# Gated cross-attention block on one core: x kept in SBUF, own banks for the output projection and the FFN, projections two groups ahead of scores

### What is the reference?

```python
def layernorm(x):                       # over the last axis, eps 1e-5, no affine part
    return (x - mean(x)) / sqrt(var(x) + 1e-5)

def xattn(query, key, value):           # B 32, L 128, 256 features
    q = (query @ wq.T + bq)             # key and value likewise, with wk, bk and wv, bv
    # the (32, 128) rows are taken by the reference as they come: 16 heads of 16 features
    scores = einsum('bhid,bhjd->bhij', q, k) / sqrt(16)   # q.reshape(B, L, 16, 16), so that
    weights = softmax(scores, axis=-1)                    # 'h' is the token and i, j are heads
    out = einsum('bhij,bhjd->bhid', weights, v).reshape(B, L, 256)
    return out @ wo.T + bo

def ffn(x, weight):                     # ternary weight
    scale = max(mean(abs(weight)), 1e-5)
    w = clip(round(weight / scale), -1, 1)
    return x @ (w * scale).T

x = x + tanh(g_xattn) * xattn(layernorm(x), ctx, ctx)
x = x + tanh(g_ffn) * ffn(layernorm(x), W_ffn)
```

### Which lines change?

- x stays in SBUF from its load to the store of the result, in 26 slots of x_all; LayerNorm reads it, bo is added in place, then the two residuals. The second load (x_res), the tiles x1 and y and their buffers go. The result is stored from x_all.
- The tokens of a group are ordered differently within q, k, v and the attention's output, so that the output rows come in the order of x.
- The output projection has the bank p_out and the FFN the bank p_ffn. For that, p_turn and p_x1t share the bank p_tx.
- Scores come 13 steps after the first LayerNorm (9 before), values 14 (10), the output projection 19 (15), the FFN 20 (17), in the same step as the transposes ahead of it, and at its end. There are 52 steps in place of 50, and one more on VectorE for the last result. On TensorE the step's order is scores, values, turn of x and ctx, transposes of x1n, output projection, projections and turn of the probabilities, FFN. Scores and values were adjacent before as well.
- The reads of q, k, v and of the attention's output stand in other places of SyncE's step. x is loaded four steps ahead (two before).
- The start: the weights come one by one, over the queues of SyncE and ScalarE, and are turned in steps 1, 4 and 7; zero-fills are divided over GpSimd, ScalarE and VectorE, and the first turns of x use two banks in alternation.

```diff
-LAG = dict(ln1=0, turn=1, project=5, score=9, value=10, out=15, x1t=16, ffn=17, store=18)
-CHUNKS = ((0, 1), (2,), (3, 4), (5,))
+LAG = dict(ln1=0, turn=1, project=5, score=13, value=14, out=19, x1t=20, ffn=20)
+CHUNKS = ((0, 1), (2, 3), (4,), (5,))
+AHEAD = 4
+C_AHEAD = 2
+SLOTS = 26
...
+        x_all = sb("x_all", [P, SLOTS, D])
         c_in = sb("c_in", [P, 4, D])
-        x_res = sb("x_res", [P, 4, D])
         xn = sb("xn", [P, 2, D])
-        x1 = sb("x1", [P, 4, D])
         x1n = sb("x1n", [P, 2, D])
-        y = sb("y", [P, 2, D])
...
-        p_turn = ps("p_turn")
+        p_tx = ps("p_tx")
         p_value = ps("p_value")
-        p_x1t = ps("p_x1t")
-        p_of = ps("p_of")
-        w_loaded = sem("w_loaded")
-        w_loaded2 = sem("w_loaded2")
+        p_out = ps("p_out")
+        p_ffn = ps("p_ffn")
+        p_turn, p_x1t = p_tx[:, 0:256], p_tx[:, 256:512]
...
+        w_loaded = sems("w_loaded", 5)
...
+        def begun(s, stage):
+            return max(0, min(NT, s - LAG[stage] + 1))
...
             def load_x(t):
-                if t >= 4:
-                    sp.wait_ge(xn_ready, t - 3)
-                sp.dma_start(x_in[:, t % 4, :], x[t, :, :]).then_inc(x_loaded[t % 4], 16)
+                if t >= 8:
+                    sp.wait_ge(xn_ready, t - 7)
+                if t >= SLOTS:
+                    sp.wait_ge(y_stored[(t - SLOTS) % 4], 16 * ((t - SLOTS) // 4 + 1))
+                sp.dma_start(x_all[:, t % SLOTS, :], x[t, :, :]).then_inc(x_loaded[t % 8], 16)
...
-            def load_res(o):
-                if o >= 4:
-                    sp.wait_ge(x1_ready, o - 3)
-                sp.dma_start(x_res[:, o % 4, :], out_rows(x, o)).then_inc(res_loaded[o % 4], 16)
...
+            def store(f):
+                sp.wait_ge(y_ready, f + 1)
+                sp.dma_start(out[f, :, :], x_all[:, f % SLOTS, :]).then_inc(y_stored[f % 4], 16)
             def step(s):
+                a = s - LAG["value"]
+                if a >= GROUP and a % GROUP == 0 and a // GROUP <= NG:
+                    read_attn(a // GROUP - 1)
+                if AHEAD <= s + AHEAD < NT:
+                    load_x(s + AHEAD)
+                if AHEAD <= s + C_AHEAD < NT:
+                    load_c(s + C_AHEAD)
+                if s == 1:
+                    load_gates()
+                    load_weight(3)
+                    load_weight(4)
+                f = at(s - 1, "ffn")
+                if f is not None:
+                    store(f)
                 n = s - LAG["project"]
-                if n >= 0 and n % GROUP == 1 and n // GROUP < NG:
+                if n >= 0 and n % GROUP == 3 and n // GROUP < NG:
                     read_q(n // GROUP)
-                if n >= 0 and n % GROUP == 3 and n // GROUP < NG:
                     read_k(n // GROUP)
                 if n >= GROUP and n % GROUP == 0 and n // GROUP <= NG:
                     read_v(n // GROUP - 1)
-                a = s - LAG["value"]
-                if a >= GROUP and a % GROUP == 0 and a // GROUP <= NG:
-                    read_attn(a // GROUP - 1)
-                if 2 <= s + 2 < NT:
-                    load_x(s + 2)
-                    load_c(s + 2)
-                o = s + 2 - LAG["out"]
-                if 0 <= o < NT:
-                    load_res(o)
-                o = at(s, "store")
-                if o is not None:
-                    sp.wait_ge(y_ready, o + 1)
-                    sp.dma_start(out_rows(out, o), y[:, o % 2, :]).then_inc(y_stored[o % 2], 16)
                 if 0 <= a < NT and a % GROUP == GROUP - 1:
                     write_attn(a // GROUP)
             load_x(0)
-            load_c(0)
-            load_weights(range(3), w_loaded)
+            load_weight(0)
             load_x(1)
-            load_c(1)
+            load_x(2)
+            load_c(2)
+            load_x(3)
+            load_c(3)
             load_biases()
-            load_gates()
             for s in range(STEPS + 1):
-                if s == 1:
-                    load_weights((3, 4), w_loaded2)
                 step(s)
-            for i in range(2):
-                sp.wait_ge(y_stored[i], 16 * (NT // 2))
+            for i in range(4):
+                sp.wait_ge(y_stored[i], 16 * (NT // 4))
...
+            pool.memset(q_z[:, 0, :, :, :], 0.0).then_inc(q_zeroed, 1)
...
                     pool.wait_ge(bo_ready, 1)
-                pool.wait_ge(res_loaded[o % 4], 16 * (o // 4 + 1))
-                nc.gpsimd.tensor_tensor(x_res[:, o % 4, :], x_res[:, o % 4, :], bo_gated[:, :], ALU.add
...
-                if s in (1, 4):
-                    pool.memset(q_z[:, s // 4, :, :, :], 0.0).then_inc(q_zeroed, 1)
-                if s in (2, 5):
-                    pool.memset(k_z[:, s // 4, 0:2, :, :], 0.0).then_inc(k_zeroed, 1)
-                if s in (3, 6):
-                    pool.memset(k_z[:, s // 4, 2:4, :, :], 0.0).then_inc(k_zeroed, 1)
+                pool.wait_ge(xn_ready, o + 1)
+                nc.gpsimd.tensor_tensor(x_all[:, o % SLOTS, :], x_all[:, o % SLOTS, :], bo_gated[:, :], ALU.add
+                                        ).then_inc(bias_added, 1)
...
-                o = s + 1 - LAG["out"]
+                    layer_norm(ln2_chain, x_all[:, o % SLOTS, :], x1n[:, o % 2, :], 2 + o % 2, o).then_inc(x1n_ready, 1)
+                o = s + 2 - LAG["out"]
                 if 0 <= o < NT:
                     add_bias(o)
-                fill(s)
+                if s == LAG["project"] + 1:
+                    pool.memset(k_z[:, 0, 2:4, :, :], 0.0).then_inc(k_zeroed[0], 1)
+                if s == LAG["project"] + 3:
+                    pool.memset(q_z[:, 1, :, :, :], 0.0).then_inc(q_zeroed, 1)
+                if s == LAG["project"] + 5:
+                    pool.memset(k_z[:, 1, 0:2, :, :], 0.0).then_inc(k_zeroed[1], 1)
             for s in range(STEPS):
                 step(s)
...
-                src = p_proj[i % 2][:, :]
-                to = nat[:, c, :]
+                src, to = p_proj[i % 2][:, :], nat[:, c, :]
                 if c < 2 * KC:
-                    src = src.rearrange("p (h a r) -> p h a r", h=8, a=2)
-                    to = to.rearrange("p (a h r) -> p h a r", a=2, h=8)
+                    src = src.rearrange("p (q h y) -> p h q y", q=SQ, h=8)
+                    to = to.rearrange("p (h q y) -> p h q y", q=SQ, h=8)
+                else:
+                    src = src.rearrange("p (w h y) -> p h w y", w=8, h=8)
+                    to = to.rearrange("p (h w y) -> p h w y", w=8, h=8)
                 act.activation(to, src, ACT.Identity, bias=bias_col[:, c:c + 1]).then_inc(nat_ready, 1)
+                write_chunk(g, c)
...
+                if s == 1:
+                    weight_hi(0)
+                if s == 4:
+                    weight_hi(1)
+                    weight_hi(2)
+                o = at(s, "x1t")
+                if o is not None:
+                    act.wait_ge(x1_turned, o + 1)
+                    if o >= 2:
+                        act.wait_ge(ffn_done, o - 1)
+                    act.activation(x1_t[:, o % 2, 0, :], p_x1t, ACT.Copy).then_inc(x1_hi, 1)
                 n = at(s, "project")
                 chunks = () if n is None else CHUNKS[n % GROUP]
...
-                if s == 3:
+                if s == 7:
                     weights_of()
+                if s == 11:
+                    fill_k(1, 1)
+            load_c(0)
+            load_weight(1)
+            load_c(1)
+            load_weight(2)
+            act.wait_ge(dve_const, 1)
+            fill_k(0, 0)
             for s in range(STEPS):
                 step(s)
...
+                f = at(s - 1, "ffn")
+                if f is not None:
+                    dve.wait_ge(ffn_done, f + 1)
+                    dve.scalar_tensor_tensor(out=x_all[:, f % SLOTS, :], in0=p_ffn[:, 0:D], scalar=scal[:, 4:5],
+                                             in1=x_all[:, f % SLOTS, :], op0=ALU.mult, op1=ALU.add).then_inc(y_ready, 1)
+                t = at(s, "ln1")
+                if t is not None:
+                    dve.wait_ge(x_loaded[t % 8], 16 * (t // 8 + 1))
+                    if t >= 2:
+                        dve.wait_ge(xn_ready, t - 1)
+                    dve.bn_stats(stats[:, t % 2, :], x_all[:, t % SLOTS, :]).then_inc(stats1, 1)
+                    dve.wait_ge(stats1, t + 1)
+                    dve.bn_aggr(mv[:, t % 2, :], stats[:, t % 2, :]).then_inc(mv1, 1)
                 e = at(s, "score")
...
-                t = at(s, "ln1")
-                if t is not None:
-                    dve.wait_ge(x_loaded[t % 4], 16 * (t // 4 + 1))
-                    if t >= 2:
-                        dve.wait_ge(xn_ready, t - 1)
-                    dve.bn_stats(stats[:, t % 2, :], x_in[:, t % 4, :]).then_inc(stats1, 1)
...
-                if t is not None:
-                    dve.wait_ge(stats1, t + 1)
-                    dve.bn_aggr(mv[:, t % 2, :], stats[:, t % 2, :]).then_inc(mv1, 1)
...
```

(186 more changed lines are left out.)

126 lines of the change are left out of this document (44 added, 82 removed).

### Where does the old version spend its time?

The page is one execution under the profiler, slowest core; times in us unless marked ns, Lnnn a source line. Parts: engine busy times, 40 slices in busy tenths (PEclk is TensorE's granted clock), DMA queues, the critical chain, the costliest instruction groups (busy, mean ns, idle before and its releaser), DMA issues. The chain is left out here.

```text
span 300.2 us, 7639 instructions
## 1 busy us (share of the span) xinstructions
PE 236.8 (79%) x2870; PEld 192.2 (64%) x2870; DVE 173.6 (58%) x448; ACT 94.3 (31%) x184; POOL 137.1 (46%) x304
## 2 busy tenths in 40 slices
PE   2256573984986999989999969998999699885672
PEld 2245353773864887878778758777787477763542
DVE  1537851443561867666766745766657257874541
ACT  2322330452332444434443322343432232320110
POOL 3485840422252566455555545555343035356451
PEclk9855888998897999999999998999999899999576
DMA  6621678386787698877977797679566856516111
GB/s 175 179 87 31 150 193 210 82 208 179 217 192 216 151 264 212 217 220 201 258 213 212 200 247 207 174 220 239 146 183 179 206 140 208 157 56 198 48 35 52
DMA packets 93668, 52.28 MB, mean 174 GB/s; under 512 B 71744, under 2 KB 89536, under 8 KB 93632
## 3 DMA queue, kind: packets, MB, share of 16 engines
q1 hardware_dynamic: 43712, 39.21, 45.2%
q10 hardware_dynamic: 49920, 12.59, 19.0%
HBM read 30.81 MB, written 20.97 MB: 172 GB/s over the span
## 5 line engine op out<-in xcount | busy, mean ns | idle before, releaser
L336 POOL TENSOR_SCALAR ln_c<-mv 128x1 f32<-128x1 f32 x64 | 14.5, 227 | 137.8 <-DVE mv L583 76.9
L423 ACT ACTIVATE nat<-p_proj,bias_col 128x512 f32<-128x512 f32 x48 | 33.1, 690 | 58.9 <-PE p_proj L685 58.1
L724 PE MATMUL p_of<-wo_t,attn_in 128*128 128x256 f32 x128 | 36.8, 413 | 13.1 <-DMA attn_in<-scratch_attn 10.4
L634 PE MATMUL p_score<-k_z,q_z 128*32 128x64 f32 x1024 | 37.0, 297 | 10.5 <-issue 10.5
L433 ACT ACTIVATE xc_t<-p_tr 128x512 fp32r<-128x512 f32 x32 | 19.1, 597 | 81.4 <-PE p_tr L707 81.4
L634 PEld LDWEIGHTS p_score<-k_z,q_z 128*32 128x32 f32 x1024 | 28.8, 144 | 16.5 <-issue 13.7
L338 POOL TENSOR_TENSOR ln_c<-ln_c,neg_half 128x1 f32<-128x1 f32 x64 | 36.3, 568 | 5.3
L664 PE MATMUL p_value<-v_z,probs_t 128*32 128x68 f32 x1024 | 36.2, 294 | 1.6 <-ACT probs_t L448 1.6
L576 DVE SCALAR_TENSOR_TENSOR x<-p_of,gates_t,x_res 128x256 f32<-128x256 f32 x32 | 15.5, 484 | 36.4 <-PE p_of L724 30.5
L448 ACT ACTIVATE probs_t<-p_turn,half_bias 128x256 f32<-128x256 f32 x64 | 26.9, 471 | 26.9 <-ACT nat L423 14.3
L724 PEld LDWEIGHTS p_of<-wo_t,attn_in 128*128 128x128 f32 x128 | 23.2, 202 | 17.9 <-DMA attn_in<-scratch_attn 12.1
(11 more groups left out here) (74 smaller groups left out, 361.9 us busy)
## 6 DMA issues: line engine op xcount, KB each, us to landing
x_in<-in_x SPq DMA_DIRECT2D x32, 128.0 KB, 3.1
c_in<-in_ctx SPq DMA_DIRECT2D x32, 128.0 KB, 3.0
scratch_q<-nat ACTq DMA_DIRECT2D x16, 256.0 KB, 3.8
q_z<-scratch_q SPq DMA_DIRECT2D x16, 256.0 KB, 4.0
scratch_k<-nat ACTq DMA_DIRECT2D x16, 256.0 KB, 3.8
scratch_v<-nat ACTq DMA_DIRECT2D x16, 256.0 KB, 3.2
k_z<-scratch_k SPq DMA_DIRECT2D x64, 64.0 KB, 2.3
v_z<-scratch_v SPq DMA_DIRECT2D x32, 128.0 KB, 2.7
```

Of the source, the lines that this page charges most:

```text
L423: act.activation(to, src, ACT.Identity, bias=bias_col[:, c:c + 1]).then_inc(nat_ready, 1)
L634: last = pe.matmul(cols[32 * sq:32 * sq + 32, s2, sl, :, :], q_z[:, g % 2, :, :, :].rearrange("p a i r -> p (a i) r")[:, :, r], k_z[:, g % ...
L724: last = pe.matmul(p_of[:, 0:D], attn_in[:, o // SQ % 2, kc, o % SQ * P:o % SQ * P + P], wo_t[:, kc * D:(kc + 1) * D], start=(kc == 0), st ...
```

### How long did it take before?

| What | Value |
|---|---|
| Time, median of 3 runs | 297.01 us (296.98 to 301.36) |
| Profiled execution: its own time, its span | 301.96 us, 300.2 us |
| Mean granted TensorE clock in it | 0.912 of full speed |
| TensorE matmul busy (PE) | 236.8 us, 79% of the span |
| VectorE, ScalarE, GpSimd busy | 173.6 us, 94.3 us, 137.1 us |
| DMA traffic | 52.28 MB, 93,668 packets |

### What was expected?

TensorE was taken to bound the middle and latency the ends. From 297 us, 28 us of waits go (attn_in, own banks, scores, start) and 12 us return at the end: 281 us, range 270 to 293.

### Did it help?

The kernel now needs 5.4% less time.

| | Before | After |
|---|---|---|
| Median | 298.15 us (4 runs) | 282.55 us (4 runs, 280.6 to 283.98) |
| Ratio after to before | | 0.9456, 95% interval 0.9357 to 0.9556 |
| Span of the profiled execution | 300.2 us | 278.9 us |
| TensorE busy, idle | 236.8 us, 63.4 us | 231.7 us, 47.2 us |
| Mean granted clock | 0.912 | 0.941 |

The change makes the kernel 15.6 us faster, 5.4%. The two profiled spans differ by more, 21.3 us, as the profiled executions took 301.96 and 280.6 us: 16.2 us less idle time on TensorE and 5.1 us less busy time for the same work.

The account below looks back on a forecast made before the run.

Parts of the forecast that it names:

- TensorE sets the middle, latency the ends: Whole kernel: TensorE busy 37.80 of 40 us at 190 to 230 us; 8.20 of first 25 us, 14.21 of last 25.
- Start, 7 us forecast: First transposes' 21.8 us wait for GpSimd's xn loses about 7: two weight queues, x four steps ahead, fewer GpSimd fills.
- Work unchanged, so that only waits move the time: Whole kernel: TensorE's work stays nearly as it is, 236.75 us busy, so time moves only by what it waits.
- First scores, 6 us forecast: Scores at the head: their 10.5 us in 4 waits lose about 6, as q and k have a group more to land.
- attn_in, 8 us forecast: Out projection's wait, 10.4 us, falls to about 2: read issued ahead, attn turned earlier on VectorE, x_res loads gone.
- Own banks, 7 us forecast: FFN's wait for VectorE's x, 10.1 us in 20 waits, falls to about 3 with separate out and FFN banks.
- Given back, 12 us forecast: End: out, LayerNorm, transposes in series behind the previous tile's transposes, about 1.5 us in some eight steps, costing 12 us.
- x kept in SBUF: Out projection: dropping the x_res loads, 128 KB a step, is one reason the attn_in wait falls to about 2 us.
- The strongest way to the other side: Head: q, k, v transfers crowd it, steps stretch to DMA's pace, tail grows, ending at 305 us; slower given 0.08.

### Why was the prediction right, and where its terms were off?

The forecast was 281 us, with 28 us of waits of TensorE gone and 12 us given back in a longer tail; 282.55 us was measured, from 298.15 us. The main cause of the gain is that neither the start nor the first scores of a group hold up TensorE as they did: from the first to the last scores it now stands idle 12.4 of 189.1 us, after 22.2 of 213.6 us, with four steps' work moved into a head that is not longer (48.7 us after 49.8 us). Two runs show it: with the old start alone put back the kernel took 291.37 us (0.9674 of the kernel before, against 0.9456 and 0.9504 for the whole change), and with the scores four steps earlier again, alone, 291.95 us (0.9726). Taken singly they cost 1.7 to 2.2% and 2.2 to 2.7%, added up 3.9 to 4.9%, where the whole change is 5.0 to 5.4%; both undone at once was not tried.

Point by point:

- **TensorE sets the middle, latency the ends: right.** After the change it is busy 39.29 of 40 us between 150 and 190 us, and 22.58 of the 41.1 us after the last scores.
- **Start, 7 us forecast: right, as the wait on GpSimd's xn.** That wait fell by 7.4 us, from 21.8 to 14.4. The start alone is worth 5 to 6.5 us by the ratios and 6.8 to 10.0 us by the profiled spans, for all its parts together; they were not tried one by one. The longest wait of the old start came by a chain through VectorE's queue: VectorE waits for a weight needed later, and the statistics of the next tile stand behind. This agrees with the Trainium skill, "DVE: scalar operands, raw-bit mode, write accounting and state across instructions", section "Flops that outlive an instruction", which calls VectorE's queue one in-order queue; the trace shows 3.86 us of waiting there, inside a wait of 7.93 us on TensorE.
- **Work unchanged, so that only waits move the time: this step failed.** TensorE's busy time for the same matmuls fell by 5.1 us between the profiles, from 236.75 to 231.73 us, and was 232.51 us when the changed kernel was profiled again. It fell in the projections, 80.5 us in place of 85.9 us; the other matmuls together stayed the same within 0.4 us. The granted clock of the first 25 us went from 0.74 to 1.00 and that of the middle from 0.96 to 0.99. What gave it back is open: neither the old start alone (232.97 us) nor the scores four steps earlier alone (233.45 us) brings 236.75 us back.
- **First scores, 6 us forecast: direction right, the size too small.** The wait for q and k went from 10.5 us to nothing, and with the scores four steps earlier again it is 22.0 us in 8 waits, one for each group. The forecast read all four of the earlier waits as part of the head; they stand at 49.8, 74.9, 130.0 and 158.0 us, and the first two hold 9.8 of the 10.5 us.
- **attn_in, 8 us forecast: 7.2 us less waiting, the cause not isolated.** The wait fell from 10.4 to 3.2 us. The forecast named three reasons, of which one can be struck: with the second load of x put back as traffic the wait was 3.0 us, against 3.5 us without. Whether the read's place in SyncE's queue or the earlier transposition on VectorE does it was not tried. With the scores four steps earlier it was 0, while the scores waited 22.0 us; so the waits for q and k and for attn_in may be in part the same delay, seen at two places, which was not tested.
- **Own banks, 7 us forecast: the mis-sized term of the sum.** The wait of 10.1 us did go, but with the output projection and the FFN alone put back into one bank the kernel took 288.47 us, ratio 0.9563 (0.9468 to 0.9658), 2 to 3 us and within the noise. With the shared bank the FFN waits 4.3 us for it, and 4.3 us of the wait for x1n vanish, so that TensorE's idle time is 48.9 us, against 47.2 and 49.6 us with two banks. The profiled span is 4.3 to 7.5 us longer, of which 5.0 to 5.8 us are busy time, most of that at a lower clock in the tail: after the last scores 26.52 us at 0.61, against 22.58 us at 0.73 and 22.98 us at 0.72. The Trainium skill, "PSUM — Partial Sum Buffer", section "PSUM bank collisions raise a hardware error", has it that two engines must not access one bank and quadrant at a time even at different columns; hence the waits that a shared bank asks for. No run here shows a collision; they show only what the waits against it cost.
- **Given back, 12 us forecast: too large for the draining, and the reason was wrong.** TensorE's idle time grew by 4.4 us after the last scores (14.1 to 18.5 us). Between the last projection and the last scores there are four more steps without projections; in that stretch it stood idle 5.6 of 37.1 us, after 1.6 of 16.5 us, 4 us more. That makes 8.4 us. The forecast laid it on the output projection standing behind the transposes; with the output projection first the kernel took 285.49 us, ratio 0.9491, the same, as the waits moved from x1n to the split x1: the tail was 1.3 to 2.6 us shorter and the stretch ahead of it 4.9 to 5.5 us longer. That the chain output projection, LayerNorm, transposes, split, FFN of one tile sets the pace in either order fits this, but is not shown. That the FFN now lies in the same step as its transposes may be what lengthened the tail; it was not tried.
- **x kept in SBUF: its traffic forecast as part of attn_in; no effect found.** 4.19 MB less is moved; put back, they add no wait, and the time of 286.1 us, ratio 0.96 (0.9483 to 0.9717), cannot be told from the changed kernel's, though a cost of up to about 2.5% is not excluded by it.

The strongest way to the other side, the transfers of q, k and v crowding the head, did not come: the DMA share up to the first scores rose from 0.53 to 0.79, and the scores started 1.1 us earlier all the same.

So the time came out near the forecast partly because errors cancel: by the two traces, the start, the first scores, attn_in and the bank freed 7.4, 10.5, 7.2 and 10.1 us, 35.2 us, and 2.7 us more came from the output projection's wait on the FFN's read; 5.1 us came as busy time; and 21.9 us of waits were new (11.7 for x1n, 4.6 for the exponentials, 3.7 for the split x1, 1.9 for the reordered wo). 35.2 + 2.7 + 5.1 - 21.9 = 21.1 us, of the 21.3 us between the spans. The waits alone come to 16.0 us net, as 28 - 12 did, from terms of which several were off; that this is so close to the 15.6 us between the medians is luck, as the two profiled executions differ by 21.3 us.

### What carries over to other kernels?

When a software pipeline goes through DRAM between two stages, compare the lead of the reads with the waits at the first tile of each group; here a group more of lead cost 8.4 us of idle time in draining and took away 10.5 us of waits, and without it the kernel was 2.2 to 2.7% slower. In the start, look for instructions that wait for data needed late and stand ahead of work needed now in the same engine's queue. And sum waits with care: of those removed here, 10.1 us at a shared bank were worth 2 to 3 us at most by the ratios, because another wait took their place.

### What was not expected of the hardware?

TensorE's busy time for the same matmuls was not the same from kernel to kernel, and not where one would look first. The kernel before needed 236.75 us and the changed one 231.73 and 232.51 us. The old start has a granted clock of 0.76 in the first 27 us, where the new one has 1.00, but the kernel with it needed 232.97 us, hardly more, as only 9.70 us of TensorE's work lie in those 27 us. The highest was the kernel with one shared bank, 237.54 us, and there 3.5 to 3.9 us of the surplus lie in the tail, at 0.61 of the clock. A projection matmul took 394 ns in the median, and up to 775 ns in the changed kernel, nearly twice as long, as fits the clock's two levels, 2.4 and 1.2 GHz. A change can thus cost or give back busy time at places where TensorE waits often, which a sum of waits doesn't show.
